# Weight casts in DRAM, earlier routing and scatters, three more output tiles at the end, spaced first gathers

### What is the reference?

```python
xn = _layernorm(x)
Q, K, V = rope(xn @ qw), rope(xn @ kw), xn @ vw          # 16 heads
weights = softmax(where(causal, Q @ K.T / sqrt(1024), -1e10))
s = (weights @ V).merge_heads() @ ow
vals, sel = top_k(xn @ Wg.T, 2)                          # 2 of 8 experts
w = softmax(vals)
y = xn @ We[e].T + be[e]                                 # only e in sel counts
x = x + s * silu(w[0] * y[sel[0]] + w[1] * y[sel[1]])
```

### What does the change do?

All 16 weight columns are converted in DRAM into `we16`, six of them ahead of attention and ten between the units of groups 4 and 5; SyncE loads all 16 from there, and each column has a semaphore of its own. The routing steps come two to a unit from the twentieth unit of group 4, and the scatters start at unit 4 of group 5 (before: unit 14), with the seven padding scatters first. The transposed loads of the first two expert groups (`xs`) stand inside the units of group 7 (before: behind its last unit). VectorE takes the statistics of tiles 28 to 31 behind the four groups, not ahead of the fourth group's rope, and ScalarE's root and the reciprocal move along. `PRELUDE` goes from 14 to 20, `LAST_TILES` from 4 to 7. At `begin` 3 tiles are gathered (two gathers each), and tiles 3 to 7 after output tiles 0 to 3 (before: 8 tiles at `begin`).

```diff
+GATHER_AT = {0: (3, 4), 1: (5,), 2: (6,), 3: (7,)}
-PRELUDE = 14.0
-LAST_TILES = 4
+PRELUDE = 20.0
+LAST_TILES = 7
...
-    casts = 4
+    casts = 6
...
-            if (g, n) == (5, 4):
+            if (g, n) == (5, 1):
                 note("sx", 0)
-            if (g, n) in ((4, 2), (4, 10), (4, 18), (5, 2)):
+            if (g, n) in ((4, 6), (4, 9), (4, 12), (4, 15), (4, 18),
+                          (4, 21), (5, 0), (5, 3), (5, 6), (5, 9)):
                 note("cast", casts)
                 casts += 1
...
-            if g == 4 and n >= 16 or g >= 5 and rt < 17:
-                if g == 4 and n == 22:
-                    unit("cnt", 0)
-                    note("edt", 0)
-                if rt < 4 or g >= 5 or n >= 23:
+            if g == 4 and n == 20:
+                unit("cnt", 0)
+                note("edt", 0)
+            for _ in range(1 if g == 4 and n < 20 else 2):
+                if rt < 17 and (g >= 5 or n >= 16):
                     note("rt", rt)
                     rt += 1
...
+            if (g, n) in ((7, 5), (7, 10)):
+                note("early", 6 + (n - 5) // 5)
+            if (g, n) == (7, 12):
+                note("late", 0)
+            if (g, n) == (7, 14):
+                note("xs", 0)
+            if (g, n) == (7, 21):
+                note("xs", 1)
...
-            if (g > 5 or g == 5 and n >= 14) and n % 4 != 3 and sc < 39:
+            if (g > 5 or g == 5 and n >= 4) and n % 4 != 3 and sc < 39:
                 note("sc", sc)
                 sc += 1
...
-    note("xs", 0)
-    note("xs", 1)
...
-    we16 = nc.dram_tensor("we16", [8, 128, NE * 512], F16,
+    we16 = nc.dram_tensor("we16", [16, 128, NE * 512], F16,
...
+                elif kind == "early":        # SyncE; was GpSimd's
...
+                    e.wait_ge(scast[j], 16)
+                    e.dma_start(wcol[2 * j][:, :], we16[2 * j, :, :]
+                                ).then_inc(swe[j], 16)
...
             def cast(k):
-                e.dma_start(we16[k, :, :], we_h[2 * k + 1, :, :],
-                            max_dma_last_dim=4096).then_inc(scast, 16)
+                if k < 8:
+                    x, sem = 2 * k, scast[k]
+                else:
+                    x, sem = 2 * k - 15, scasl
+                e.dma_start(we16[x, :, :], we_h[x, :, :],
+                            max_dma_last_dim=4096).then_inc(sem, 16)
...
-                    e.dma_start(wcol[2 * j][:, :], we_h[2 * j, :, :],
-                                max_dma_last_dim=4096
-                                ).then_inc(swe[j], 16)
...
-                    for t in range(YR):
+                    for t in range(3):
                         gather(t)
+                elif kind == "ga":
+                    t = next(q for q in GATHER_AT if j in GATHER_AT[q])
+                    e.wait_ge(*made("o", (t, 1)))
+                    gather(j)
...
-                    for t in range(28, 32):
-                        stats(t)
-                    spread(28, 32)
                     recip(24, 28, 9)
-                    recip(28, 32, 10)
                 for pr in range(8):
                     rope(8 * g + pr)
                 gate_sum(g + 1)
+            for t in range(28, 32):
+                stats(t)
+            spread(28, 32)
...
-                    if t == 0 and half == 1 and c == 0:
-                        e.wait_ge(swl, 128)
+                    if t == 0 and half == 1:
+                        e.wait_ge(swl[c], 16)
```

More of the change, by code:

```diff
@@ L135, in fill_order @@
                 note("wms", 0)
-            if (g > 5 or g == 5 and n >= 14) and n % 4 != 3 and sc < 39:
+            if (g > 5 or g == 5 and n >= 4) and n % 4 != 3 and sc < 39:
                 note("sc", sc)
                 sc += 1
[L139 to L144, removed]
-    note("xs", 0)
-    note("xs", 1)
+                if sc % 4 == 1 and 13 <= sc <= 33:
+                    note("sx", (sc - 9) // 4 + 0)
     first = [("moe", (j, 0)) for j in range(HALVED)]
@@ L151, in fill_order @@
             note("qst", 8 * NG - 1)
-            note("late", 0)
+            for k in range(1, 4):
+                note("late", k)
+        elif n <= 4:
+            note("late", n + 3)
     for half in (1,):
@@ L175, in mixed @@
                 note("raw" if t < NRAW else "od", t)
+                if t in GATHER_AT:
+                    for q in GATHER_AT[t]:
+                        note("ga", q)
     def rest(lo, hi):
@@ L495, in build_nc @@
         stab, sst, svs = ring("stab", 2), ring("sst", 3), one("svs")
-        scast, sbe = one("scast"), one("sbe")
+        scast, sbe = ring("scast", 8), one("sbe")
+        scasl = one("scasl")
         s_zer, s_one, s_low, s_von = (one("s_zer"), one("s_one"),
@@ L507, in build_nc @@
         swm, swm2, sow = one("swm"), one("swm2"), one("sow")
-        swe, swl = ring("swe", 8), one("swl")
+        swe, swl = ring("swe", 8), ring("swl", 8)
         ssc, ssz = ring("ssc", 8), one("ssz")
@@ L654, in sync_prog @@
                     store_qk(j)
-                elif kind == "late":
[L656 to L669, removed]
+                elif kind == "early":
+                    if j == 0:
+                        e.wait_ge(*made("qk", (8 * 6 - 1, 1)))
+                    elif j == 1:
+                        e.wait_ge(*made("qk", (8 * 7 - 1, 1)))
+                    elif j == 2:
+                        e.wait_ge(*made("v", (31, 0)))
+                        e.wait_ge(*made("v", (31, 1)))
+                    elif j == 4:
+                        e.wait_ge(*made("qk", (8 * 7 + 3, 0)))
+                        e.wait_ge(*made("qk", (8 * 7 + 3, 1)))
+                    elif j == 6:
+                        e.wait_ge(ssc[5], 128)
+                    elif j == 7:
+                        e.wait_ge(ssc[6], 128)
+                    e.wait_ge(scast[j], 16)
+                    e.dma_start(wcol[2 * j][:, :], we16[2 * j, :, :]
+                                ).then_inc(swe[j], 16)
+                elif kind == "late":
+                    if j == 0:
+                        e.wait_ge(scasl, 128)
+                        e.wait_ge(svs, 16 * NG)
+                    elif j == 1:
+                        e.wait_ge(*made("qk", (8 * NG - 1, 1)))
+                    elif j == 4:
+                        for i in range(3):
+                            e.wait_ge(sst[i],
+                                      16 * len(range(i, 64, 3)))
+                        e.wait_ge(*gone("qk", (8 * NG - 1, 0)))
+                        e.wait_ge(*gone("qk", (8 * NG - 1, 1)))
+                    e.dma_start(wcol[2 * j + 1][:, :],
+                                we16[2 * j + 1, :, :]
+                                ).then_inc(swl[j], 16)
@@ L797, in gpsimd_prog @@
                                 ).then_inc(sbe, 16)
-                if gp in (11, 15, 19, 23):
+                if gp in (11, 15, 19, 23, 27, 31):
                     cast(gp // 4 - 2)
@@ L843, in gpsimd_prog @@
                         e.memset(zer[:, :], 0.0).then_inc(s_zer)
-                    if j < NT:
-                        t = SCAT[j]
+                    if j >= 7:
+                        t = SCAT[j - 7]
                         if t >= 28:
@@ L867, in gpsimd_prog @@
                             out_offset=bass.IndirectOffsetOnAxis(
-                                ap=padi[:, j - NT:j - NT + 1], axis=0),
+                                ap=padi[:, j:j + 1], axis=0),
                             in_=zer[:, :], in_offset=None,
@@ L1257, in vector_prog @@
                 elif kind == "ap":
+                    if j == 28:
+                        recip(28, 32, 10)
                     apply(j, j + 1)
@@ L1395, in scalar_prog @@
                         v_out(8 * g + i)
-                    root(8 * g + 4, 8 * g + 8, 2 * g + 4)
+                    if g < 3:
+                        root(8 * g + 4, 8 * g + 8, 2 * g + 4)
                 for tt in range(4):
                     turned(4 * (g + 1) + tt)
+            root(28, 32, 10)
             for kind, j, c in PLAN:
```

### What does the profiler show before the change?

One profiled execution on the slowest core, in us unless ns is written; L12 is line 12 of the kernel. 1 busy time (PEld: TensorE's weight loads), 2 busy tenths in 40 slices (PEclk: granted clock), 3 DMA queues, 4 the chain that ended last, 5 costly groups with the idle time before them and its releaser, 6 DMA issues.

```text
span 1477.9 us, 23049 instructions; the slowest of 8 cores (1415.7 to 1477.9 us)
## 1 busy us (share of the span) xinstructions
PE 1238.8 (84%) x6348; PEld 492.1 (33%) x6348; DVE 745.4 (50%) x1226; ACT 739.6 (50%) x945; POOL 385.8 (26%) x260
## 2 busy tenths in 40 slices
PE   5899886888986878957899999999997777887874
PEld 2444443333332323312333334343332222232221
DVE  6587655666743543622343444444442276665641
ACT  2122111655654554634576667676665445565650
POOL 2434431221462663510000000000000434444432
PEclk9999988999998998978999999999999868898996
DMA  9658738453466666996755567665657777689832
GB/s 277 225 186 188 169 130 197 95 114 100 159 176 220 213 202 174 229 233 239 189 139 160 152 161 186 155 185 156 169 172 241 243 255 228 209 283 296 280 121 107
DMA packets 201268, 281.25 MB, mean 190 GB/s; under 512 B 86248, under 2 KB 128232, under 8 KB 200120
## 3 DMA queue, kind: packets, MB, share of 16 engines
q1 hardware_dynamic: 177744, 210.78, 47.8%
q0 software_dynamic: 23408, 69.00, 18.5%
HBM read 160.15 MB, written 126.16 MB: 194 GB/s over the span
## 4 chain that ended last, share of the span: by engine, by line
PE 58%; DMA 12%; issue 8%; DVE 7%; SPq 6%; ACT 5%; another core or an unknown queue 3%; POOL 1%; DVEq 0%; POOLq 0%; ACTq 0%
PE PC L1537 15%; PE PV L1596 13%; PE PC L1486 6%; PE PC L1685 6%; PE PA L1573 5%; PE PB L1573 3%; ACT AR L1409 3%; PE PB L1486 3%; DMA y_sp<-AR 3%; PE PA L1486 2%; PE PC L1466 2%; DMA q_sp<-AR 2%; SPq L734 2%; DMA AR<-v_sp 2%
## 5 line engine op out<-in xcount | busy, mean ns | idle before, releaser
L1409 ACT ACTIVATE AR<-PA 128x1024 f16<-128x1024 f32 x320 | 300.4, 939 | 428.1 <-PE PA L1573 328.1
L1596 PE MATMUL PV<-AR 128*128 128x512 f16 (+3 forms) x1280 | 300.5, 359 | 23.4 <-DVE AR L1232 23.1
L1537 PE MATMUL PC<-wcol,AR 128*128 x1136 | 280.0, 383 | 36.8 <-DMA AR<-xs_sp 17.5
L1409 ACT ACTIVATE AR<-PB 128x1024 f16<-128x1024 f32 (+1 forms) x320 | 271.1, 847 | 6.7 <-remote 6.6
L789 POOL TENSOR_TENSOR AR<-AR 128x1024 f16<-128x1024 f32 x64 | 151.2, 2366 | 348.1 <-DVE AR L964 320.4
L1305 DVE COPY AR<-PC 128x512 f32<-128x512 f32 x142 | 98.2, 692 | 260.5 <-PE PC L1537 219.7
L806 POOL DMA_INDIRECT AR<-y_sp,pos1i x32 | 35.5, 1109 | 635.3 <-DMA y_sp<-AR 517.8
L1596 PEld LDWEIGHTS PV<-AR 128*128 128x128 f16 x1280 | 125.9, 100 | 173.7 <-issue 55.5
L1685 PE MATMUL PC<-AR 128*128 128x512 f16 x512 | 139.0, 417 | 34.7 <-DVE AR L1314 21.1
L1537 PEld LDWEIGHTS PC<-wcol,AR 128*128 128x128 f16 x1136 | 99.6, 98 | 190.0 <-issue 105.4
L1573 PE MATMUL PA<-AR 64*128 64x512 f16 (+1 forms) x640 | 121.8, 377 | 34.2 <-ACT AR L1409 17.8
(11 more groups left out here) (135 smaller groups left out, 1205.4 us busy)
## 6 DMA issues: line engine op xcount, KB each, us to landing
y_sp<-AR SPq DMA_DIRECT2D x142, 256.0 KB, 2.7
out_c<-AR SPq DMA_DIRECT2D x32, 512.0 KB, 4.5
v_sp<-AR SPq DMA_DIRECT2D x8, 1536.0 KB
AR<-v_sp SPq DMA_DIRECT2D x16, 768.0 KB
AR<-x_c SPq DMA_DIRECT2D x36, 256.0 KB, 4.7
q_sp<-AR SPq DMA_DIRECT2D x32, 256.0 KB
k_sp<-AR SPq DMA_DIRECT2D x32, 256.0 KB
we<-we POOLq DMA_DIRECT2D x8, 1024.0 KB, 12.3
```

Of the source, the lines that this page charges most:

```text
L1409: e.activation(pair(expb[n % 4], w0, 512), pair(PS, w0, 512), AF.Exp, scale=SC).then_inc(s_ex)
L1537: mi = e.matmul(PS, xb[:, c * 512 + ti * 128:c * 512 + (ti + 1) * 128], wcol[2 * c + half][:, bass.ds(rv, 512)], start=(c == 0), stop=(c = ...
L1596: mi = e.matmul(PV2[:, 512 * p2 + w0:512 * p2 + 512], vS[b][:, kc * VP + p2 * 64: kc * VP + p2 * 64 + 128], expb[n % 4][:, 512 * p2 + w0:5 ...
```

### How long did it take before?

| what | value |
|---|---|
| time, median of 3 runs | 1491.31 us (1474.69 to 1524.36) |
| time of the profiled execution | 1479.49 us |
| its span, the slowest core (core 7) | 1477.9 us |
| spans of the 8 cores | 1415.7 to 1477.9 us |
| TensorE matmul busy | 1238.8 us (84%) |
| VectorE busy / ScalarE busy | 745.4 us (50%) / 739.6 us (50%) |
| DMA | 281.25 MB, mean 190 GB/s over the span |
| conversion in DRAM, `we<-we` | 8 DMAs of 1024 KB |

### What happened to the run time?

Faster: a run takes 3.9% less time than it did.

The changed kernel takes 1427.42 us in the median of four runs, the kernel before 1483.0 us beside it; the ratio is 0.961, with a 95% interval of 0.952 to 0.971. The profiled execution took 1413.61 us against 1479.49 us. In some executions one half of the chip (four cores) goes at a lower granted clock and takes longer: ratios, and the mean spans in the first four experiments, are of executions without that, and the last five experiments, where few are free of it, are also compared by the mean span of cores 0 to 3, in the median of each kernel's executions.

A forecast was written before the change was run, and what follows sets the result against it. TensorE was taken to bound the kernel (84% busy), with gains only where it waits for transfers. The terms 14 + 15 + 10 - 10 gave about 29 us off 1479, so 1451 us, range 1425 to 1480.

The forecast's parts named there:

- Three kept tiles fill about 10 us: At the end, TensorE's 12.2 us wait for the last attention results: three kept tiles fill about 10 us.
- The first wait should go, half of the second, about 20 us, 5 returned: At the first expert product: the 17.5 us token wait goes, half the 10.2 us copy wait; 20 us, 5 returned.
- About 14 us ahead of attention: Ahead of attention: moved statistics remove VectorE's 10.3 us wait, more filler covers most of TensorE's 6.5 us; about 14 us.
- 10 us for the 16 MB more: Eight more conversions through DRAM: about 16 MB more, some 85 us of transfer at 190 GB/s, mostly hidden; 10 us cost.
- The spaced gathers, counted as 0: First gathers spaced among the output tiles: a gain of 0 to 5 us, counted as 0.
- the way to a slower time: Groups 4 to 7: denser transfers delay attention's loads and stores, ending at 1505 us; slower by over 2% given 0.07.

The follow-up runs named there:

- the first four experiments: Changed kernel with only its front kept, eight columns converted into SBUF, scatters late, or four kept tiles; ratios to the kernel before 0.988, 0.976, 0.980, 1.000.
- the last five experiments: Changed kernel again, with filler as for four, with eight first gathers; kernel before with seven kept tiles, without and with spaced gathers: 61, 35, 59, 12, 20 us under before.
- output half alone: Kernel before with seven kept tiles and the spaced gathers, nothing of the front; mean span of cores 0 to 3 1422 us, 20 under before.

### Why the prediction held, and which of its steps failed

The prediction said faster, 1451 us, from four gains and one cost, 29 us in all. The gain is about twice that: the mean span of the eight cores fell from 1446 to 1390 us, 48 of these 56 us being idle TensorE time. The time of 1427.42 us lies 2 us inside the lower end of the range, and the two fastest runs (1413.61 and 1415.78 us) lie below it. That it is inside owes more to the width of the range, and to luck, than to the sum.

**The main cause of the measured outcome** has two parts of about the same weight. One is the rate at which the planner deals out filler: with seven tiles kept for the end instead of four it moves five attention steps out of the output stage into the stages ahead. With the seven tiles kept but the filler dealt out as for four, the mean span of cores 0 to 3 was 35 us under the kernel before on the same chip, with the whole change 61 us: the rate is worth some 26 us. The other is the way into the expert stage, where TensorE on the slowest core waited 17.5 us for the scattered tokens: with the front of the change alone (conversions in DRAM, earlier routing and scatters, moved statistics, more filler ahead) the mean span of all cores was 25 us under the kernel before on its chip. That leaves some 10 us for the three kept tiles themselves, across two chips.

**"Three kept tiles fill about 10 us" of the wait for the last attention results: the step that failed.** The term was mis-sized. With four tiles kept and all else as changed, nothing was left at the slowest core (ratio 1.000, 0.989 to 1.011), and 17 of the 56 us of the mean span; the two last stages took 326 us and not 292. So keeping three tiles more is worth over 30 us there and not 10. The filling itself does happen: with seven tiles kept and the filler dealt out as for four, TensorE idled 13 us after the last score, nearly all of it behind its last matmul, where the kernel before idled 24 us with a wait of 12.2 us in it. What the prediction did not read in the code is another use of `LAST_TILES`: the constant also leaves the sum from which the planner computes its filler rate. Moving the steps made the stages ahead 9 us longer in the mean of cores 0 to 3 (843 us against 834), with some 50 matmuls more in them, and the two last stages 32 us shorter (287 against 319): some 23 us net in these profiles. In the output stage TensorE waited 24 to 25 us on these cores, ahead of output matmuls, for VectorE's combining of the gathered rows, and 15 us with the steps moved; and the granted clock was 0.92 and not 0.87. How much of the 32 us each of these makes is open. The moved steps also lengthen the end: small waits come back behind a gather of 6.3 us, so that TensorE's idle time after the last score is 22 us in the changed kernel. The Trainium skill, in "Perfetto Trace Analysis", section "Optimization Strategy", says that where a kernel's most contended engine changes over its regimes, interleaving these may improve performance. This trace agrees in the gain but not in the condition: TensorE is the busiest engine in both stages (472 of 502 us in the expert stage, 216 of 282 in the output stage, on one core with the steps not moved).

**"The first wait should go, half of the second, about 20 us, 5 returned": right in mechanism, and somewhat small.** The waits of 17.5 and 10.2 us are both gone, the stage to the first expert product is 26 us shorter (42 of its matmuls now run ahead of attention) and the expert stage has 9 us less idle time. One reason for the size: the 17.5 us were read on the core where that wait is shortest; on the eight cores it is 17.5 to 27.3 us, 22 in the mean. With the scatters late again the wait came back as 15.1 us on the slowest core, and the gain of the mean span shrank from 56 to 41 us; with the eight columns converted on their way into SBUF again it shrank to 42 us. Both parts are needed, and the second for a reason the prediction only half named: the scatters were still early, and TensorE hardly waited for the tokens (1.5 us at most), but a transposed load then held SyncE's queue for 13 to 39 us (8 to 9 us in the changed kernel), and on the slowest core the stores of v and q took 18 to 19 us beside GpSimd's conversions, and TensorE stood still in attention (30.7 us in one wait on one core). The Trainium skill, in "DMA: Bandwidth & Descriptors", section "Issuing engines are not separate DMA queues", says that DMAs of all issuing engines end on the same 16 DMA engines and interleave; this trace agrees, as the slowest of SyncE's transposed loads on that core landed after 43.9 us, the median one after 8.2 us. So what the route through DRAM seems to buy is the time of the conversions: it takes them out of that crowded stretch.

**"About 14 us ahead of attention": missed.** VectorE's 10.3 us wait for the tokens is gone, yet the stage takes 252 us and not 249 and has only 4 us less idle time. The 6 us more filler are done in it (42 matmuls more), but TensorE still waits 7.8 us for the first values (6.5 before). These now take longer to come: on the same core (3) the chain ahead of the first scores ends with their load, of 9.9 us before and 16.8 us after, while the busy share of the DMA engines in this stage rose from 0.70 to 0.78. No run put the statistics or the extra filler back alone.

**"10 us for the 16 MB more": not seen.** The prediction put the 16 MB at 190 GB/s, some 85 us of transfer, and let 10 us of it show. But in the profile that rate belongs to DMA totals in which the traffic grew by 8.4 MB, so the same rate gives some 44 us. The share in which the DMA engines are busy on the way to the first expert product rose from 0.71 to 0.91 in the mean of the cores, and that stage got shorter; with the eight columns converted on their way into SBUF the share was 0.91 as well, and the stage 22 us longer. So that share does not tell what the traffic costs; the way to a slower time did not occur.

**"The spaced gathers, counted as 0": right with the whole change.** With eight first gathers at begin the changed kernel's last two stages took 288 us, with three and the spacing 287. With the old front, seven kept tiles took 12 us off without the spacing and 20 us with it, on two chips; so some us are not excluded there.

What stays open: front alone 25 us, output half alone 20, together 60. In the changed kernel the output stage goes at a mean granted clock of 0.90, with the old front and seven kept tiles at 0.87, which fits a part of the rest, but no run separates it.

### What carries over to other kernels?

Where a planner deals out filler by a cost model, read a constant's every use before pricing it: a tile kept for the end also changes the rate everywhere else, and the same step can cost far less in one stage than in another (here five steps cost 9 us in the stages ahead and 32 us in the last two). Lost time at the border of two stages can have two sources that each bring it back alone (late scatters, crowded transfers); take one away and most of the gain doesn't show. Read a wait on all cores before pricing it: the slowest core can be the one where it is shortest.

### What did the hardware show that I had not expected?

The granted clock of one and the same stretch differed between chips or hours: the stage ahead of attention, with the same matmuls but a little filler, had a mean of 0.96 in the first pair of profiles and 0.93 to 0.96 in the last five, and 0.89 to 0.92 in four profiles on another chip (means between the two levels, 1.2 and 2.4 GHz); the stage was 4 to 13 us longer there (257 to 266 us against 252). Two kernels with four tiles kept, which differ only in when the first tiles are gathered, from the first output product on, had stages ahead of it that summed to 1101 and 1123 us on that chip, so a difference of 20 us between two single profiles says nothing unless the stage in which it lies holds the edit.
